# Extra bf16 products on TensorE ahead of sixteen early steps of an eight-core diffusion-block kernel

### Which function is being tuned?

```python
mod = (silu(c) @ wmod).reshape(32, 6, 1, 128)      # sa, ca, ga, sb, cb, gb
h = layernorm(x) * (1 + ca) + sa
x = x + ga * scan_layer(h)
h = layernorm(x) * (1 + cb) + sb
x = x + gb * two_layers(h)

def scan_layer(x):                                  # per sequence, 256 x 128
    x_in, z = split(x @ W_in.T)
    x_in, z = tanh(x_in), sigmoid(z)
    dt = sigmoid((x_in @ W_x.T)[..., :1] * W_dt[:, 0] + b_dt)
    a = exp(-softplus(dt))
    h_t = a_t * h_(t-1) + (1 - a_t) * x_in_t
    return layernorm(h * z) * gamma + beta + x
def layer(x):                                       # twice
    x = x + local_attention(shift(x) @ wqkv) @ wo
    return x + (a * gelu(g)) @ w2 + b2              # a, g = split(layernorm(shift(x)) @ w1 + b1)
```

### What does the change do?

The sixteen-step list of unread products in the order of TensorE grows: the counts behind `+` now sum to 126 (14 before). They run before the bank's wait and no longer after it. They multiply a constant bf16 tile `still` (128x256, set by GpSimd at its start), 256 columns wide, and they write into the bank that was given out longest ago, or one not used yet, after a wait for that bank's last reader. One such product also goes in front of each product of the two modulation steps and the two bias steps (`between`, 18 in all), into the upper half of the step's own bank. The order, the banks and the waits of the other work are as before.

```diff
--- before.py
+++ after.py
@@ -54,12 +54,12 @@
 
 ORDER = {
     "tensor": """
-        mod_mm.0@0+6 b_T0.0@0+2 outer_mm.0@1 b_x.0@2 b_z.0@3 b_T0.1@4 b_dtmm.0@2 b_z.1@1 b_x.1@5 gate_mm.0@2
-        b_dtmm.1@5 b_T0.2@1 b_mean1.0@3 b_var1.0@5 b_z.2@2 b_x.2@0 b_mean2.0@3+1 b_var2.0@2+1 b_dtmm.2@0
-        b_mean1.1@4+1 b_T0.3@2 b1_mm.0@3 b_var1.1@0 q_proj0.0@5 q_proj1.0@3 b_mean1.2@0 b_mean2.1@1 b_x.3@7
-        b_var1.2@2 b_var2.1@5 b1_mm.1@2 v_proj1.0@5 b_dtmm.3@7 b_z.3@1 q_proj1.1@6+3 b_mean2.2@1 q_proj0.1@3
-        b_mean1.3@5 b_var2.2@2 b_var1.3@0 qT_mm1.0@0 v_proj0.0@2 kT_mm0.0@6 kT_mm1.0@0 qT_mm0.0@1 s_mm1.0@6
-        s_mm0.0@0 v_proj1.1@3 q_proj0.2@4 q_proj1.2@6 v_proj0.1@2 kT_mm0.1@4 b_mean2.3@5 pT_mm11.0@0 b_var2.3@2
+        mod_mm.0@0+26 b_T0.0@0+14 outer_mm.0@1 b_x.0@2 b_z.0@3 b_T0.1@4+4 b_dtmm.0@2+5 b_z.1@1 b_x.1@5 gate_mm.0@2
+        b_dtmm.1@5 b_T0.2@1 b_mean1.0@3 b_var1.0@5+12 b_z.2@2 b_x.2@0 b_mean2.0@3+9 b_var2.0@2+9 b_dtmm.2@0
+        b_mean1.1@4+10 b_T0.3@2 b1_mm.0@3+5 b_var1.1@0 q_proj0.0@5 q_proj1.0@3+4 b_mean1.2@0+2 b_mean2.1@1 b_x.3@7
+        b_var1.2@2 b_var2.1@5 b1_mm.1@2 v_proj1.0@5 b_dtmm.3@7 b_z.3@1 q_proj1.1@6+18 b_mean2.2@1 q_proj0.1@3
+        b_mean1.3@5 b_var2.2@2 b_var1.3@0 qT_mm1.0@0 v_proj0.0@2 kT_mm0.0@6 kT_mm1.0@0 qT_mm0.0@1+1 s_mm1.0@6+1
+        s_mm0.0@0+2 v_proj1.1@3 q_proj0.2@4 q_proj1.2@6+4 v_proj0.1@2 kT_mm0.1@4 b_mean2.3@5 pT_mm11.0@0 b_var2.3@2
         qT_mm0.1@1 kT_mm1.1@4 pT_mm10.0@0 s_mm0.1@1 qT_mm1.1@6 pT_mm00.0@5 pT_mm01.0@4 v_proj0.2@3 s_mm1.1@6
         q_proj0.3@4 oT_mm1.0@0 q_proj1.3@1 oT_mm0.0@0 pT_mm01.1@6 kT_mm1.2@7 wo_mm.0@0 pT_mm00.1@7 qT_mm1.2@6
         c_mean.0@3 kT_mm0.2@0 pT_mm11.1@1 pT_mm10.1@2 v_proj1.2@6 qT_mm0.2@1 oT_mm0.1@7 oT_mm1.1@2 s_mm1.2@0
@@ -157,7 +157,7 @@
 
 
 ONCE = (
-    "c_in vec_in row_in0 row_in1 row_in2 row_in3 qk_newton0 qk_newton1 x_in ident_in win_in wmod_in wgate_in tab_in late_in wq_in layer1_in v_mix0 v_mix1 out_stored"
+    "c_in vec_in row_in0 row_in1 row_in2 row_in3 qk_newton0 qk_newton1 x_in ident_in win_in wmod_in wgate_in tab_in late_in wq_in layer1_in v_mix0 v_mix1 out_stored still_set"
 ).split()
 
 
@@ -175,7 +175,7 @@
 
 def banks():
 
-    bank_of, before, idle_products, last = {}, {}, {}, {}
+    bank_of, before, idle_products, idle_bank, last = {}, {}, {}, {}, {}
     for entry in ORDER["tensor"].split():
         if "@" not in entry:
             continue
@@ -183,11 +183,15 @@
         name, unit = step.split(".")
         bank, _, idle = place.partition("+")
         idle_products[name, int(unit)] = int(idle or 0)
+        unused = [b for b in range(8) if b not in last]
+        idle_bank[name, int(unit)] = (unused[0], None) if unused else (next(iter(last)), last[next(iter(last))])
         mine = [int(bank) + k for k in range(2 if name in TWO_BANKS else 1)]
         bank_of[name, int(unit)] = mine[0]
         before[name, int(unit)] = sorted({last[b] for b in mine if b in last})
-        last.update({b: (name, int(unit)) for b in mine})
-    return bank_of, before, idle_products
+        for b in mine:
+            last.pop(b, None)
+            last[b] = (name, int(unit))
+    return bank_of, before, idle_products, idle_bank
 
 
 def build(nc, x, xT, cT, wmod, w_inT, w_outer, vecs, qk_scales, wqkv, wo, w1, w2, rot_tab, mask, ident_bf, ident, outT):
@@ -199,7 +203,7 @@
         names = [n for n in dict.fromkeys([*ONCE, *steps]) if n not in SHARED]
         sig = {n: ctx.enter_context(nc.semaphore(n)) for n in names}
         ps = ctx.enter_context(nc.psum_tensor("ps", [128, 8, 512], F32))
-        bank_of, before, idle_products = banks()
+        bank_of, before, idle_products, idle_bank = banks()
         engine_of = {step: engine for engine in ORDER for step in order(engine)}
 
 
@@ -226,6 +230,7 @@
         rot = sb("rot", [128, DEPTH, TILES, 4, DH])
         qks = sb("qks", [128, DEPTH, 2, DH])
         biases = sb("biases", [128, 3])
+        still = sb("still", [128, L], BF16)
         vec = sb("vec", [128, N_VEC])
         b1f = sb("b1f", [128, DEPTH, 6])
         bdt_half = sb("bdt_half", [128, 1])
@@ -368,21 +373,29 @@
 
             def take_bank(name, u):
 
-
+                if idle_products[name, u]:
+                    bank, owner = idle_bank[name, u]
+                    pe.wait_ge(sig["still_set"], 1)
+                    if owner:
+                        pe.wait_ge(sig[FREED_BY[owner[0]]], owner[1] + 1)
+                    for _ in range(idle_products[name, u]):
+                        mm(ps[:, bank, 0:L], still[:, 0:D], still[:], start=True, stop=True)
                 for owner, unit in before[name, u]:
                     pe.wait_ge(sig[FREED_BY[owner]], unit + 1)
-                if idle_products[name, u]:
-                    pe.wait_ge(sig["consts_set"], 1)
-                for _ in range(idle_products[name, u]):
-                    mm(ps[:, bank_of[name, u], 0:D], avg[:], avg[:], start=True, stop=True)
+
+            def between(name, u):
+
+                mm(ps[:, bank_of[name, u], L:2 * L], still[:, 0:D], still[:], start=True, stop=True)
 
 
             def mod_mm(u, name, vectors):
 
                 take_bank(name, 0)
                 pe.wait_ge(sig["silu_set"], 1)
+                pe.wait_ge(sig["still_set"], 1)
                 pe.wait_ge(sig["wmod_in" if name == "mod_mm" else "wgate_in"], 16)
                 for k, j in enumerate(vectors):
+                    between(name, 0)
                     last = mm(full(name, 0)[:, SEQS * k:SEQS * (k + 1)], wmods[:, D * j:D * (j + 1)], csilu[:],
                               start=True, stop=True)
                 last.then_inc(sig[name], 1)
@@ -575,9 +588,11 @@
 
                 take_bank("b1_mm", l)
                 pe.wait_ge(sig["vec_in"], 32)
+                pe.wait_ge(sig["still_set"], 1)
                 pe.wait_ge(sig["layer1_in" if l else "late_in"], 32 if l else 80)
                 for half in range(2):
                     for k, (lo, m) in enumerate(CHUNKS):
+                        between("b1_mm", l)
                         last = mm(ps[0:m, bank_of["b1_mm", l], 3 * half + k:3 * half + k + 1],
                                   w1s[:, l, half * HID + lo:half * HID + lo + m], vec[:, V_LN_B + l:V_LN_B + l + 1],
                                   start=True, stop=True)
@@ -1230,6 +1245,7 @@
         @block.gpsimd
         def _(pool):
             g = nc.gpsimd
+            g.memset(still[:], 0.0625).then_inc(sig["still_set"], 1)
 
 
             def wq_low(l):
```

### What did one profiled run look like?

One profiled execution on the slowest core, in us unless ns is written; L12 is line 12 of the kernel. 1 busy time (PEld: TensorE's weight loads), 2 busy tenths in 40 slices (PEclk: granted clock), 3 DMA queues, 4 the chain that ended last, 5 costly groups with the idle time before them and its releaser, 6 DMA issues.

```text
span 211.2 us, 5525 instructions; the slowest of 8 cores (208.0 to 211.2 us)
## 1 busy us (share of the span) xinstructions
PE 192.6 (91%) x1890; PEld 149.9 (71%) x1890; DVE 178.6 (85%) x394; ACT 177.2 (84%) x513; POOL 96.8 (46%) x81
## 2 busy tenths in 40 slices
PE   6697989898868999999999996996999999999992
PEld 6475666676646877879878875765868977977681
DVE  1755778997999999999959999999989988574895
ACT  5366999987999998899897985999899899788950
POOL 0000151919678639378375066184988570401100
PEclk9999988759999999999999999999999999999999
DMA  4978230000020200202000000200200112000001
GB/s 96 233 202 293 69 133 2 0 0 0 5 47 0 56 3 2 51 2 48 9 0 2 3 0 0 53 2 0 53 3 2 29 28 50 3 0 3 18 33 50
DMA packets 4908, 8.36 MB, mean 40 GB/s; under 512 B 1041, under 2 KB 2706, under 8 KB 4882
## 3 DMA queue, kind: packets, MB, share of 16 engines
q1 hardware_dynamic: 4594, 7.76, 13.8%
q10 hardware_dynamic: 288, 0.26, 0.5%
HBM read 5.40 MB, written 0.52 MB: 28 GB/s over the span
## 4 chain that ended last, share of the span: by engine, by line
PE 70%; ACT 15%; DVE 6%; issue 4%; DMA 2%; DVEq 0%; SPq 0%; ACTq 0%
PE ps L545 7%; PE ps L510 7%; PE ps L469 5%; PE ps L501 5%; ACT prob L742 4%; PE ps L594 4%; PE ps L526 4%; PE ps L447 4%; PE ps L448 3%; PE ps L569 3%; PE ps L449 3%; PE ps L570 2%; PE ps L571 2%; PE ps L558 2%; DMA x_row<-in_x 2%
## 5 line engine op out<-in xcount | busy, mean ns | idle before, releaser
L742 ACT ACTIVATE prob<-ps,nmax 128x128 f32<-128x128 f32 x128 | 45.1, 406 | 2.1 <-DVE nmax L1068 2.1
L1271 POOL TENSOR_TENSOR qk_u<-qk_u,rn 128x512 f32<-128x512 f32 x28 | 29.6, 1080 | 16.5 <-DVE rn L1054 16.5
L1263 POOL TENSOR_TENSOR qk_u<-qk_u,qk_w 128x1024 f32<-128x1024 f32 x12 | 29.1, 2424 | 5.6 <-DVE qk_w L1106 5.6
L742 ACT ACTIVATION_READ_ACCUMULATOR prob<-ps,nmax 128x1 f32 x128 | 31.3, 247 | 0.0
L1275 POOL TENSOR_TENSOR prob<-prob,lrec 128x1024 f32<-128x1024 f32 x11 | 21.3, 1941 | 13.8 <-DVE lrec L1075 13.8
L1094 DVE TENSOR_TENSOR qk_u<-ps,rot 128x1024 f32<-128x1024 f32 x16 | 19.5, 1216 | 2.1 <-ACT qk_sq L688 1.9
L1068 DVE TENSOR_REDUCE nmax<-ps 128x8 f32<-128x1024 f32 x16 | 19.4, 1219 | 1.7 <-PE ps L501 1.6
L1106 DVE TENSOR_TENSOR qk_w<-ps,rot 128x512 f32<-128x512 f32 x32 | 20.4, 679 | 0.0
L469 PE MATMUL ps<-idf,qk_u 128*128 128x128 f32 x128 | 18.0, 276 | 2.3 <-DVE qk_w L1106 1.8
L1036 DVE TENSOR_REDUCE ss<-qk_sq 128x16 f32<-128x1024 f32 x16 | 19.3, 1208 | 0.0
L510 PE MATMUL ps<-idf,prob 128*128 128x128 f32 x128 | 18.1, 278 | 1.1 <-ACT prob L742 1.1
(11 more groups left out here) (154 smaller groups left out, 539.5 us busy)
## 6 DMA issues: line engine op xcount, KB each, us to landing
V<-V SPq DMA_DIRECT2D x16, 128.0 KB, 2.5
wq<-in_wqkv SPq DMA_DIRECT2D x2, 768.0 KB, 7.3
w1s<-in_w SPq DMA_DIRECT2D x2, 341.0 KB, 13.1
x_row<-in_x SPq DMA_DIRECT2D x4, 128.0 KB, 4.7
X<-in_xT SPq DMA_DIRECT2D x1, 512.0 KB, 7.2
wos<-in_wo SPq DMA_DIRECT2D x1, 512.0 KB, 10.8
outT<-X SPq DMA_DIRECT2D x4, 128.0 KB, 1.8
w2s<-in_w SPq DMA_DIRECT2D x1, 384.0 KB, 11.1
```

What stands on the lines that cost most here:

```text
L742: last = f(prob[:, t, h, :], ps[:, bank_of[f"s_mm{t}", u] + h // 4, o], ACT.Exp, bias=nmax[:, t, h:h + 1], accum_out=lsum[:, t, h:h + 1])
L1263: g.tensor_tensor(qk_u[:, u % 2, t, :], qk_u[:, u % 2, t, :], qk_w[:, t, :], ALU.add).then_inc(sig[f"rot{t}"], 1)
L1271: g.tensor_tensor(x, x, r, ALU.mult).then_inc(sig[f"{'qk'[which]}_unit{t}"], 1)
```

### How long did it take before?

| | |
|---|---|
| time, median of 3 runs | 213.05 us (212.37 to 213.28) |
| the profiled execution: its time, its span | 213.35 us, 211.2 us on the slowest core |
| span of the 8 cores | 208.0 to 211.2 us |
| mean granted TensorE clock of the cores | 0.959 to 0.983 |
| busy share: TensorE, VectorE, ScalarE, GpSimd | 91%, 85%, 84%, 46% |
| chain that ended last | TensorE 70%, ScalarE 15%, VectorE 6%, issue 4%, DMA 2% |

### What did the forecast say?

In the first 50 us TensorE's clock was taken to set part of the pace, with ScalarE the limit after 17.60 us. Sum: 213.05 - 2.7 - 1.3 + 0.2 = 209.2 us, range 206.2 to 212.5.

### What happened to the run time?

The kernel now needs 0.7% less time.

The changed kernel takes 210.98 us (median, 210.67 to 211.51) against 212.91 us (212.37 to 213.28) for the kernel before on the same chip: ratio 0.993, 95% interval 0.9903 to 0.9957. It is faster by 1.9 us; 3.85 us were forecast.

A forecast was written before the change was run, and what follows sets the result against it.

The forecast's parts named there:

- the clock would come up by about 6 us and stay up: TensorE under the added bf16 products: clock up by about 6 us and staying up, the condition for both savings.
- the opening: Stretch to 17.60 us: a faster TensorE gives back most of ScalarE's 3.5 us of idle time, about 2.7 us.
- six slow entries of the query projection: Later low-clock stretch: six entries at 0.43 us each; halved, they give 1.3 us.
- the two terms: Savings of 2.7 us in the stretch to 17.60 us and 1.3 us from six later entries at low clock.
- the carrying: After the savings: they should last to the end because engines are dense afterwards, less 0.2 us for fillers outlasting a wait.
- The first term: Stretch to 17.60 us: about 2.7 us back from ScalarE's 3.5 us idle; ScalarE is the limit after that.
- The start: Ahead of the first transposes: 26 products fill about 5 us, 14 more the next wait; row statistics set the start anyway.
- The slow case of the forecast: Clock stays low: 40 fillers hold first transposes to about 10.3 us, later groups add some 2 us; 217 us, slower 0.11.

### Why the forecast saw the right way and twice the gain

The forecast was 209.2 us, 3.85 us less than before; the change gave 1.9 us.

**The main cause: the clock of TensorE did not stay up.** The forecast said that the clock would come up by about 6 us and stay up. It came up at 4.0 to 6.9 us on the eight cores, but on some of them it fell once more, from about 61 to 65 us, and the time is that of the slowest core. The added products end ahead of that place; TensorE waits 1.75 us there for VectorE to free a bank, is busy for 0.05 and 0.20 us of two microseconds, and then works at a granted clock of 0.50. In the profiled execution this hit three cores of eight, which took 207.9 to 208.6 us, while the other five took 205.9 to 206.7 us. With 18 more of the same products, 15 of them ahead of that wait, no core fell and the kernel took 209.34 us against 211.58 us for the change on the same chip and 212.53 us for the kernel before.

**The step that failed.** The forecast added 2.7 us for the opening and 1.3 us for six slow entries of the query projection near 45 us, and let the sum carry to the end because the engines are dense afterwards. From the slowest core before to the slowest core after, ScalarE's instructions led by 2.5 us at 40 us and by 4.0 us at 54 us, so the two terms measured 2.5 and 1.5 us. What failed is the carrying: of the 4.0 us, 1.3 were lost in the low stretch. ScalarE and VectorE were full as TensorE entered it (1.00 us each of the microsecond from 60 us), and still TensorE at half its clock became the engine that was waited for: ScalarE had 0.47 us of work in the microsecond from 63 us. The trace of the kernel before already held the wait, 1.76 us on the core that the forecast read. On another core of that execution the clock fell behind it, and eight transposes took 1.91 us and not 1.04.

**The first term.** The forecast took all 2.7 us from ScalarE's idle time up to 17.60 us and counted nothing behind that, as ScalarE would then be the limit. Of its 3.51 us of idle time in two waits, 1.9 us came back, and the lead at 18 us was 1.8 us; the rest of the 2.5 us was won between 18 and 30 us. The mechanism was right, its size up to 17.60 us was too large, and that the total came out near 2.7 us is in part luck.

**The start.** The forecast said that the row statistics set the start of the first transposes, so that the 40 products at the front cost nothing. They did cost: on the slowest core the rows had landed, VectorE waited 3.00 us for the first modulation product, and the transposes started at 8.79 us. Without these 40 products the transposes started at 5.84 to 7.39 us on the eight cores, with them at 7.41 to 8.79 us. But without them the clock came up later, and the kernel took 0.9959 of the time before, as against 0.993 and 0.9956 with them on two other chips. So this step was wrong, and what it cost in the end is not larger than the difference between chips.

**The terms do not add up one by one.** The forecast read one core and treated the slow stretches as separate losses. With only the 94 products of the opening the kernel took 1.0043 of the time before, with only the 32 later ones 1.0028, with all 126 0.993 and 0.9956 on two chips, and with 18 more at the last gap 0.9885 and 0.9852. In each of the kernels that leave a gap open the traces show cores on which the clock falls, and the slowest of eight is taken; where both were timed on one chip, 2.2 of 3.2 us came with the last gap.

**The other side.** The slow case of the forecast, 217 us for a clock that stays low under the added products, did not come about. On the slowest core the 26 at the start took 5.73 us, 0.22 us each, at the low level; the 14 behind the first modulation step took 1.69 us, 0.12 us each, at the high one.

The windows of the traces show the two levels of the clock, 0.50 and 1.00, and other values only where a window holds both. The page "TensorE: Matmul & The Clock Gate" of the Trainium skill, section "What's actually happening", says that the gate passes half of the pulses or all, and that activity releases it. The two levels agree; a release by activity fits the changed kernel, where the clock came up on all eight cores at 4.0 to 6.9 us as the 26 products ran or just behind them, and less plainly the slowest core before, where TensorE was recorded busy for 9.30 of 9.40 us from 8.20 us and the clock came up at 26.26 us. The same page of the Trainium skill, section "HAM oscillation — how this bites in real kernels", describes work that waits, lets the clock drop and starts the next batch cold. The trace agrees in the drop behind a wait, with eight transposes at 1.91 us and not 1.04; but the first four transposes behind the wait still took 0.63 us, as on a core that did not fall, and the clock fell only 1.7 us after they had begun.

Three things stay open. The same wait of 1.75 us let the clock fall on some cores and not on others, and why was not tested. In both traces of the change the cores that fell are those whose clock had come up last (6.0 to 7.0 us, against 4.0 to 5.6 us on the others); without the 40 products at the start this order does not hold. Then, the 18 products gave 2.2 us in the times, while the low stretch cost the slowest core 1.3 us of lead: the time exceeds the longest span by 2.0 to 3.7 us with the change and by 1.8 to 2.1 us with the 18 more, and the traces do not show how the starts of the cores lie against each other. Last, even with no low stretch the gain is 2.7 and 3.2 us on two chips and not 3.85; what the rest went to is not shown. The forecast's rows come from one execution of 213.35 us and its base is 213.05 us, while the kernel before took 211.88 and 212.53 us on these chips.

### What carries over to other kernels?

When a kernel on many cores is to be kept at the high clock by extra work, list every wait of TensorE, not only those ahead of the work that runs slowly now, and look at all cores: a gap that costs nothing on the core that was read can lower the clock on another, which is then the slowest. A saving on one core counts only up to the core that loses it again, so closing all gaps but one may show little of the gain. Where no bank is free for unread products, the bank of a step that is not urgent can take them ahead of that step, and the step then runs inside the gap.

### What did the runs show of the hardware that was not expected?

Cores that run the same program end far apart, and which ones are slow changes from one execution to the next: in the profiled execution of the kernel before, spans go from 208.0 to 211.2 us, and the other seven cores lead the slowest by 0.5 to 3.2 us at the end. A stretch in which TensorE is recorded as busy need not bring the clock up: f32 products kept it busy for 9.30 of 9.40 us from 8.20 to 17.60 us on core 2 of the kernel before, the projection took 1.22 us and still 1.06 us at 21.94 us, and the clock came up at 26.26 us. It was not the type alone, as on the other seven cores the same f32 products had it up at 4.96 to 22.81 us. In the changed kernel, behind the 26 bf16 products that begin at 1.10 us, it was up at 4.0 to 6.9 us on all eight. And up to its first recorded event the clock column says 1.00 even where products take twice as long (0.22 us each for the first 26 on core 7, 0.12 us for the next 14), so the durations have to be read there.
